# Self-attention mask as a factor on the exponentials (GpSimd) in place of a product added to the scores (TensorE)

## What was changed

The mask product leaves TensorE's second pass of the self-attention, and the score products no longer add to a bank that it opened. The constant `mask4` (0 or 4, fp16) becomes `grow` (1 or e, fp32). A new function `grow_future` on GpSimd waits for each fill's exponential and multiplies the fill in place by `grow`, the same 128x128 matrix for its four sub-heads. Five of the eight multiplications stand behind `low_self`, three behind the cross-attention's `ln_power`. The value products wait for the new semaphore `a_grown` in place of the exponentials' own.

```diff
@@ -92,7 +92,7 @@
         wr_hi, wr_lo = sb("wr_hi", [P, EC, NE], F16), sb("wr_lo", [P, EC, NE], F16)
         wr_st = sb("wr_st", [P, EC, NE])
         cos, sin = sb("cos", [P, HEADS]), sb("sin", [P, HEADS])
-        mask4 = sb("mask4", [P, P], F16)
+        grow = sb("grow", [P, P])
         grp8 = sb("grp8", [P, P])
         gam, bet = sb("gam", [P, EC]), sb("bet", [P, EC])
         lam_in = sb("lam_in", [P, 4, HEADS])
@@ -364,13 +365,25 @@
             def ln_power(t, b):
                 power(t.mv[:, 1:2], t.s_res, t.ve, t.rstd, t.s_var, t.s_rstd_ok, b)
 
+            def grow_future(b, fills):
+
+                for f in fills:
+                    pool.wait_ge(A.s_exped, FILLS * b + f + 1)
+                    pool.tensor_tensor(A.pt[:, f, :, :], A.pt[:, f, :, :],
+                                       grow[:].unsqueeze(1).to_broadcast([P, NI, P]),
+                                       ALU.mult).then_inc(A.s_grown, 1)
+
             def body(b, a0, a1, a2, p, c, d):
                 if p:
                     ln_power(A, b - 2)
                 if a1:
                     low_self(b)
+                if a2:
+                    grow_future(b - 1, range(0, 5))
                 if d:
                     ln_power(C, b - 4)
+                if a2:
+                    grow_future(b - 1, range(5, FILLS))
                 if a0:
                     rope_sum(b + 1)
                 if a2:
@@ -819,22 +832,18 @@
                     pe.wait_ge(*((A.s_rope, b + 2) if rotated else (A.s_vin, b + 1)))
                 stack_T(t.qs, t.one, t.s_reT)
 
-            def exp_scores(t, b, masked, fills):
+            def exp_scores(t, b, fills):
 
                 for f in fills:
                     if f == 0:
                         pe.wait_ge(t.s_reqt, b + 1)
                     if f >= 2:
                         pe.wait_ge(t.s_exped, FILLS * b + f - 1)
-                    if masked:
-                        pe.matmul(t.sc[:, f % 2, :].rearrange("p (j n) -> p j n", j=NI), id16[:],
-                                  mask4[:].unsqueeze(1).to_broadcast([P, NI, P]), start=True, stop=False,
-                                  skip_group_check=True)
                     r = slice(SLOTS * (f % 4), SLOTS * (f % 4) + SLOTS)
                     for j in range(NI):
                         c = NI * (f // 4) + j
                         ins = pe.matmul(t.sc[:, f % 2, j * P:(j + 1) * P], t.kt[r, c, :], t.qt[r, c, :],
-                                        start=not masked, stop=True, skip_group_check=masked)
+                                        start=True, stop=True)
                     ins.then_inc(t.s_expfill, 1)
 
             def values_self(b, k, cross):
@@ -845,7 +854,7 @@
 
                     pe.wait_ge(A.s_dve, NA_STEPS * (b - 1) + OUT_READ)
 
-                pe.wait_ge(A.s_exped, FILLS * b + 4 * (k + 1))
+                pe.wait_ge(A.s_grown, FILLS * b + 4 * (k + 1))
                 for a_ in range(2):
                     for g in range(4):
                         r = 4 * a_ + g
@@ -914,36 +923,36 @@
                 if c:
                     stack_k(C, b - 3)
                 if a2:
-                    exp_scores(A, b - 1, True, range(0, 2))
+                    exp_scores(A, b - 1, range(0, 2))
                 if d:
                     values_cross(b - 4, 0, done(b - 1))
                 if c:
...
                     stack_k(A, b)
                 if a2:
-                    exp_scores(A, b - 1, True, range(6, 7))
+                    exp_scores(A, b - 1, range(6, 7))
                 if c:
                     max_scores(C, b - 3, range(5, 6))
                 if a2:
-                    exp_scores(A, b - 1, True, range(7, FILLS))
+                    exp_scores(A, b - 1, range(7, FILLS))
                     values_self(b - 1, 0, d)
                 if c:
                     max_scores(C, b - 3, range(6, FILLS))
...
@@ -1711,7 +1720,7 @@
         "cos": (np.cos(ang) / np.float32(WSCALE)).astype(np.float32),
         "sin": (np.sin(ang) * sign / np.float32(WSCALE)).astype(np.float32),
 
-        "mask4": np.where(n[:, None] > n[None, :], 4.0, 0.0).astype(np.float16),
+        "grow": np.where(n[:, None] > n[None, :], np.exp(np.float32(1)), np.float32(1)).astype(np.float32),
         "id16": np.eye(P, dtype=np.float16),
         "id32": np.eye(P, dtype=np.float32),
         "grp8": np.where(n[:, None] // 8 == n[None, :] // 8, 0.125, 0.0).astype(np.float32),
```

More of the change, by code:

```diff
@@ L158, in build @@
         A.x2t_hi, A.x2t_lo = sb("a_x2t_hi", [P, EC, P], F16), sb("a_x2t_lo", [P, EC, P], F16)
+        A.s_grown = sem("a_grown")
         A.s_rdve = sem("a_rdve")
@@ L260, in _ @@
             sp.dma_start(wq_st, a["wqkvT"].rearrange("(c p) n -> p c n", p=P)).then_inc(s_wq, 16)
-            for dst, src in ((id16, "id16"), (cos, "cos"), (sin, "sin"), (mask4, "mask4"),
+            for dst, src in ((id16, "id16"), (cos, "cos"), (sin, "sin"), (grow, "grow"),
                              (grp8, "grp8"), (gam, "gamma"), (bet, "beta")):
@@ L922, in body @@
                 if a2:
-                    exp_scores(A, b - 1, True, range(2, 4))
+                    exp_scores(A, b - 1, range(2, 4))
                 if a1:
@@ L928, in body @@
                 if a2:
-                    exp_scores(A, b - 1, True, range(4, 5))
+                    exp_scores(A, b - 1, range(4, 5))
                 if c:
@@ L935, in body @@
                 if a2:
-                    exp_scores(A, b - 1, True, range(5, 6))
+                    exp_scores(A, b - 1, range(5, 6))
                 if c:
@@ L967, in body @@
                 if c:
-                    exp_scores(C, b - 3, False, range(0, 2))
+                    exp_scores(C, b - 3, range(0, 2))
                 if a0:
@@ L976, in body @@
                 if c:
-                    exp_scores(C, b - 3, False, range(2, 4))
+                    exp_scores(C, b - 3, range(2, 4))
                 if a1:
@@ L987, in body @@
                 if c:
-                    exp_scores(C, b - 3, False, range(4, 5))
+                    exp_scores(C, b - 3, range(4, 5))
                 if a2:
@@ L991, in body @@
                 if c:
-                    exp_scores(C, b - 3, False, range(5, 6))
+                    exp_scores(C, b - 3, range(5, 6))
                 if a1:
@@ L997, in body @@
                 if c:
-                    exp_scores(C, b - 3, False, range(6, FILLS))
+                    exp_scores(C, b - 3, range(6, FILLS))
                 if a1:
```

## The computation

```python
def _L0_attn_ref(x, w_qkv, wo, ..., gamma, beta):
    ...
    add_mask = jnp.triu(jnp.ones((s, s), x.dtype), k=1)
    def sdpa(qh, kh):
        scores = jnp.einsum('bhqd,bhkd->bhqk', qh, kh) * scaler + add_mask
        p = jax.nn.softmax(scores, axis=-1)
        return jnp.einsum('bhqk,bhkd->bhqd', p, v)
    out = sdpa(q1, k1) - lam * sdpa(q2, k2)
    ...
x = _layernorm(x + _L0_attn_ref(x, ...), axis=-1)
x = _layernorm(x + _L0_xattn_ref(x, ctx_512, ctx_512), axis=-1)
x = _layernorm(x + _L0_ffn_ref(x, ...), axis=-1)
```

## Baseline

| what | value |
|---|---|
| time before, median of 3 runs (lowest, highest) | 1013.17 us (1012.81, 1014.08) |
| time of the profiled execution | 1007.48 us |
| its span | 1005.7 us |
| busy in the span: TensorE, VectorE, ScalarE, GpSimd | 862.9, 665.6, 508.0, 180.3 us |
| busy from 284 to 340 us (56 us): TensorE, VectorE, ScalarE, GpSimd | 49.80, 42.64, 34.52, 11.76 us |
| granted TensorE clock from 284 to 340 us | 0.85 |

### One profiled run, no edit

How to read it: one execution, slowest core, us unless ns; L and a number is a source line. 1 busy time by engine, 2 the same in 40 slices (tenths; PEclk the granted TensorE clock), 3 DMA queues, 4 the chain that set the end, 5 groups by cost and what they waited for, 6 DMA issues and landing times. The chain is left out here.

```text
span 1005.7 us, 21588 instructions
## 1 busy us (share of the span) xinstructions
PE 862.9 (86%) x7471; PEld 542.7 (54%) x7472; DVE 665.6 (66%) x1508; ACT 508.0 (51%) x941; POOL 180.3 (18%) x290
## 2 busy tenths in 40 slices
PE   3877889988889888898967698999899999999981
PEld 1434545554555555455533354555677777777641
DVE  2367676677776777777753498778565556655595
ACT  3434566565566555565544255545444444445333
POOL 3112121222111222112110006500000000000275
PEclk9667799877898777898776799999999999999996
DMA  7170000000000000000000237632111111111133
GB/s 219 58 262 6 7 7 12 5 5 10 10 11 10 0 10 10 10 5 1 1 1 1 81 111 225 226 134 99 33 44 42 44 50 42 42 42 48 41 113 115
DMA packets 37353, 55.16 MB, mean 55 GB/s; under 512 B 7744, under 2 KB 30784, under 8 KB 37312
## 3 DMA queue, kind: packets, MB, share of 16 engines
q1 hardware_dynamic: 34240, 46.21, 14.5%
q0 software_dynamic: 3072, 8.39, 2.6%
HBM read 35.19 MB, written 16.52 MB: 51 GB/s over the span
## 5 line engine op out<-in xcount | busy, mean ns | idle before, releaser
L1552 PE MATMUL ps<-wr,xr_hi 128*128 x624 | 129.8, 300 | 5.8 <-DVE th L1399 5.8
L578 DVE TENSOR_REDUCE c_qs<-ps 128x4 f16<-128x512 f32 x128 | 82.4, 690 | 56.2 <-PE ps L811 54.8
L578 DVE TENSOR_REDUCE a_qs<-ps 128x4 f16<-128x512 f32 x128 | 83.6, 689 | 43.3 <-PE ps L811 43.3
L1552 PE MATMUL ps<-xg_hi,wsh 128*128 128x512 f16 x320 | 102.6, 383 | 4.1 <-DVE xg_lo L1389 4.1
L1248 ACT ACTIVATE th<-ps 128x384 f32<-128x384 f32 (+1 forms) x118 | 57.2, 485 | 85.1 <-PE ps L1552 84.6
L448 ACT ACTIVATE a_pt<-ps 128x512 f32<-128x512 f32 x128 | 74.5, 602 | 39.1 <-PE ps L836 38.0
L1552 PE MATMUL ps<-wr,xr_lo 128*128 x312 | 93.6, 300 | 0.0
L448 ACT ACTIVATE c_pt<-ps 128x512 f32<-128x512 f32 x128 | 70.1, 600 | 44.3 <-PE ps L836 44.2
L1224 POOL DMA_INDIRECT wst<-ys,sl x32 | 31.5, 985 | 300.8 <-DMA ys<-y_sb 291.6
L1396 DVE SCALAR_TENSOR_TENSOR th<-th,ps 128x384 f32<-128x384 f32 (+1 forms) x118 | 65.1, 552 | 23.1 <-ACT th L1248 22.8
L1253 ACT ACTIVATE hs<-th 128x384 f16<-128x384 f32 x78 | 36.6, 469 | 80.9 <-DVE th L1399 80.9
(11 more groups left out here) (219 smaller groups left out, 1807.5 us busy)
## 6 DMA issues: line engine op xcount, KB each, us to landing
wst<-in_wx SPq DMA_DIRECT2D x30, 640.0 KB, 4.2
xs<-zero SPq DMA_DIRECT2D x1, 4992.0 KB, 17.0
xin<-xs SPq DMA_DIRECT2D x39, 128.0 KB, 2.0
ys<-y_sb SPq DMA_DIRECT2D x39, 128.0 KB, 1.7
a_x<-in_x SPq DMA_DIRECT2D x16, 128.0 KB, 2.1
x_all<-in_x SPq DMA_DIRECT2D x1, 2048.0 KB, 10.2
out<-x_all SPq DMA_DIRECT2D x4, 512.0 KB, 3.0
xin<-x_all SPq DMA_DIRECT2D x3, 512.0 KB, 5.3
```

The source lines that it names most:

```text
L578: dve.tensor_reduce(qs[:, c:c + 4, f % 4, USED], t.sc[:, f % 2, :].rearrange("p (j n) -> p j n", j=4), AX.X, ALU.max, negate=True).then_in ...
L1552: ins = pe.matmul(o, l[x], r[y], start=(first and n == 0), stop=(last and n == m - 1), skip_group_check=not (first and last))
```

## Expected

The prediction took TensorE's in-order chain in the attention stage as the bound, its second value products waiting for GpSimd's eighth multiplication. It summed 1013 + 35 (delay) + 5 (lower clock) to about 1053 us, range 1028 to 1078.

## Measured

New time over old: 1.0574, so slower.

The changed kernel takes 1069.37 us, median of 10 runs (1066.36 to 1070.99), and the kernel before, in 10 runs taken with it, 1010.98 us (1004.55 to 1015.41). The ratio is 1.0574, with a 95% interval of 1.0547 to 1.0600: slower by 5.7%, about 58 us. The prediction said 1053 us, in a range of 1028 to 1078.

A forecast was written before the change was run, and what follows sets the result against it.

The forecast's parts named there:

- The chain: Eight GpSimd multiplications end to end behind the low halves: second value products start about 2.2 us later per block, 35 us.
- The clock's term: TensorE at the value products: a stall of some 4 us may bring the lower clock, 0.3 us per block, 5 us.
- The forecast's two terms: Per block, 2.2 us of later value products and 0.3 us of lower TensorE clock: 35 and 5 us together.
- shorter score products: TensorE ahead of the second value products: scores without mask products only lengthen the wait; no size given.
- The way to the other side: Multiplications of about 0.9 us, GpSimd done by 318.7, TensorE giving back some 1.5 us per block: 990 us; faster 0.14.

## Review

### Why the prediction was right, and which term was too small

**Main cause.** The change made the kernel 58 us slower (1010.98 to 1069.37 us, ratio 1.0574, 1.0547 to 1.0600) because eight multiplications of 1.27 us (median 1265 ns) stand one behind another on GpSimd, and TensorE's second value products (the half that reads the last four fills) wait for the eighth. The first may start only when GpSimd is through with the low halves, its subtractions for the next block's queries and keys, which stand behind the previous block's output projection. Two parts add up in each block: the second value products start 2.1 us later (10.87 us behind the low halves, 8.74 before), and TensorE, idle for 3.3 us ahead of them, comes out at a granted clock of 0.50 in place of 1.00, which makes the next piece of its work 5.66 us long in place of 3.78. With only four of the eight fills multiplied and the other four masked by products on TensorE, so that GpSimd is done before TensorE asks, the kernel took 989.63 us, 1.8% below the kernel before (1007.44 us in the same series).

**The chain was right.** The forecast laid the eight multiplications end to end behind the low halves, at the length of an add of the same size, and had the second value products about 2.2 us late per block (its own figures, 321.5 less 319.39, give 2.1), 35 us in all. The trace shows 2.1. With TensorE's wait filled by products of no use, so that the clock stayed at 1.00, the kernel took 1041.43 us, 34 us above the kernel before in that series (1007.44 us): about the forecast's 35 us by themselves.

**The clock's term was the one mis-sized.** The forecast saw that a stall of some 4 us might bring the lower clock, and put 0.3 us per block, 5 us in all. It measured 1.9 us per block, six times as much, and filling the wait gave 25 to 28 us back (1069.37 to 1041.43 us; ratios to the kernel before 1.0574 and 1.0329). The step that failed is the amount of work that runs at the lower clock: it is not a few products but the value products (1.93 us in place of 1.07), the six products of the value projection and the first scores behind them, and nothing in this stretch hides it, as TensorE was busy all through it before. The kernel before showed the price elsewhere: after idle gaps eight transposes took 1.03 us at a granted clock of 0.50, against 0.62 at 1.00. The Trainium skill, "TensorE: Matmul & The Clock Gate", Part 1, says that a clock gate follows how busy the engine has lately been, and that it passes either 1.2 or 2.4 GHz; the trace agrees, with 0.50 behind the wait and 1.00 where the wait was filled.

**The sum.** 2.1 and 1.9 us make 4 us per block, 64 us for 16 blocks; measured were 58. The kernel before loses some clock of its own: two of ten iterations in the middle lasted 33.5 us at a granted clock of 0.75, the others about 30 at 0.83 to 0.88, so that the mean step grew by 3.4 us, 54 us for 16. The forecast's two terms made 40. The time lies 16 us above the forecast and inside its range because the range left 25 us to that side, and not because the clock's price was foreseen.

**What the removed products were worth.** The forecast held that shorter score products would only lengthen the wait. That is wrong, though it did no harm to the sum, which laid the multiplications without a gap. With the products back in place beside the multiplications the kernel took 1096.52 us, 27 us more than without them: GpSimd then waits 0.58 us for an exponential and 1.04 us for a variance, both behind TensorE's scores (some 0.8 us of the second are an add on VectorE that takes 1.22 us beside the multiplications in place of 0.42), and the second value products start 12.56 us behind the low halves. With neither products nor multiplications it took 968.55 us, against 1007.44 of the kernel before in that series. So the products were worth some 39 us of their 58.5 us busy, and the multiplications cost about 100 us against that kernel.

**The way to the other side did not come.** The forecast's rival was a multiplication of about 0.9 us. It took 1.27, and the mean of 1290 ns in the changed kernel is that of the in-place add in the kernel before, 1261 ns, within 3%.

### What to carry to other kernels

Before work is moved to an idle engine, lay it end to end on that engine from the moment it may begin, and set the end against the moment when the reader now starts: eight multiplications on an engine busy 18% of the time cost 58 us, four of them, with the other four fills left to TensorE, came with a gain of 18. Where the new wait falls on TensorE, price also what runs behind it at the lower clock, here nearly as much as the wait's own delay; if work can be moved only in part, move as much as ends before it is asked for.

### What the runs showed of the hardware beyond that

VectorE's add of the cross-attention's residual, two inputs from SBUF, takes 424 ns in the kernel before and 1157 ns beside the multiplications of the changed kernel; without the multiplications it is back at 425. Groups of VectorE from 116 to 452 us in the kernel before (count, busy us, mean ns, idle us before):

```profile
L675 DVE TENSOR_TENSOR c_y<-c_t,x_all 128x256 f32<-128x256 f32 x11 | 4.7, 424 | 1.5
```

The same group in the changed kernel:

```profile
L688 DVE TENSOR_TENSOR c_y<-c_t,x_all 128x256 f32<-128x256 f32 x10 | 11.6, 1157 | 1.3
```

In the kernel with four multiplications, where in one iteration the last of them ends 0.57 us after the add has begun, it takes 836 ns on average. The 0.7 us lie off the path in the changed kernel: GpSimd takes the variance that hangs on this add at 316.64, straight behind its fifth multiplication. With the products put back beside the multiplications they come onto it: GpSimd waits 1.04 us for the variance, and the add takes 0.8 us longer than before. Not every instruction of VectorE beside the multiplications is slower: the scaling of the normalized rows behind this add took 1.51 us in the changed kernel's iteration (from 318.54) and 0.40 in that of the kernel with TensorE's wait filled (from 308.17), against 0.40 before; the runs do not show what decides it. The Trainium skill, "GPSIMD Engine Reference", section 1 (Specifications), says that GpSimd shares its SBUF interfaces with VectorE and names contention with VectorE instructions that have two SBUF inputs; the two rows of the add agree. No run here had the multiplications with another load on VectorE, so how much of the 1.27 us they owe to VectorE stays open.
